# First x on the sync queue, B gathered three pairs sooner, and the base splits in another order

**Profiler page.** The page is one execution under the profiler, slowest core; times in us unless marked ns, Lnnn a source line. Parts: engine busy times, 40 slices in busy tenths (PEclk is TensorE's granted clock), DMA queues, the critical chain, the costliest instruction groups (busy, mean ns, idle before and its releaser), DMA issues.

```text
span 610.7 us, 13500 instructions
## 1 busy us (share of the span) xinstructions
PE 593.5 (97%) x4383; PEld 349.0 (57%) x4384; DVE 471.6 (77%) x1303; ACT 144.7 (24%) x290; POOL 128.5 (21%) x195
## 2 busy tenths in 40 slices
PE   4999999999998999989999999999999999999997
PEld 3344444344433444457767676767676767676773
DVE  3068778878887779698888897879987889887863
ACT  3100000200020002154333523225342325231324
POOL 4010002121111220060022231313131313131312
PEclk9999999999999999999999999999999999999999
DMA  8998998998999987111022222222232223231322
GB/s 264 407 394 315 309 301 293 325 312 301 315 409 402 355 310 254 44 59 39 17 65 90 74 87 71 87 71 91 63 94 68 88 64 97 62 93 60 94 72 86
DMA packets 43427, 106.90 MB, mean 175 GB/s; under 512 B 8450, under 2 KB 17666, under 8 KB 43394
## 3 DMA queue, kind: packets, MB, share of 16 engines
q1 hardware_dynamic: 30914, 76.04, 36.0%
q0 software_dynamic: 6784, 21.51, 10.6%
q10 hardware_dynamic: 5696, 8.95, 4.3%
HBM read 98.09 MB, written 8.39 MB: 174 GB/s over the span
## 4 chain that ended last, share of the span: by engine, by line
PE 86%; DVE 6%; DMA 4%; issue 1%; DVEq 0%; SPq 0%; ACTq 0%; POOL 0%; another core or an unknown queue 0%
PE wide L546 26%; PE bank L653 20%; PE bank L661 10%; PE bank L741 8%; PE wide L724 8%; PE y_wide L577 4%; DVE c_pair L1108 3%; DMA ring<-adapters_dram 3%; PE y_wide L699 3%; PE wide L561 2%; DMA x_in<-x_seq_dram 1%; PE bank L674 1%; PE bank L677 1%; PE bank L673 1%; PE bank L754 1%
## 5 line engine op out<-in xcount | busy, mean ns | idle before, releaser
L546 PE MATMUL wide<-ring,x_in 128*64 128x512 f32 x960 | 209.5, 592 | 1.8 <-DMA ring<-adapters_dram 1.5
L546 PEld LDWEIGHTS wide<-ring,x_in 128*64 128x64 f32 x960 | 73.0, 137 | 126.7 <-issue 126.7
L1306 DVE STREAM_TRANSPOSE x_tok<-xres 32x128 f32<-32x128 f32 x464 | 140.3, 302 | 6.0
L1108 DVE STREAM_TRANSPOSE c_pair<-wide 32x256 f32<-32x256 f32 x240 | 107.1, 446 | 39.5 <-issue 22.1
L955 ACT ACTIVATE act_sb<-wide 128x512 f32<-128x512 f32 x120 | 66.3, 608 | 191.3 <-PE wide L724 191.3
L653 PE MATMUL bank<-c_hi,base_t 128*128 128x512 f32 x384 | 102.3, 390 | 0.0
L430 POOL DMA_INDIRECT xres<-xT_dram,row_in x32 | 34.3, 1073 | 230.1 <-DVE out_sb L1296 226.8
L653 PEld LDWEIGHTS bank<-c_hi,base_t 128*128 128x128 f32 x384 | 71.9, 188 | 15.4
L661 PE MATMUL bank<-c_lo,base_t 128*128 (+1 forms) x256 | 78.0, 390 | 0.0
L468 POOL COPY c_all<-c_pair 128x512 f32 x30 | 19.4, 672 | 213.7 <-DVE c_pair L1108 213.7
L870 ACT ACTIVATE small<-small 128x1 f32<-128x1 f32 x16 | 3.2, 203 | 218.2 <-DVE small L1144 218.2
(11 more groups left out here) (166 smaller groups left out, 605.1 us busy)
## 6 DMA issues: line engine op xcount, KB each, us to landing
ring<-adapters_dram SPq DMA_DIRECT2D x128, 512.0 KB, 5.9
x_in<-x_seq_dram ACTq DMA_DIRECT2D x32, 256.0 KB, 4.9
down_sb<-down_dram SPq DMA_DIRECT2D x32, 128.0 KB
up_raw<-up_dram SPq DMA_DIRECT2D x62, 64.0 KB
ar_sb<-lora_a_router_dram ACTq DMA_DIRECT2D x1, 544.0 KB, 4.3
mix_sb<-mix_dram SPq DMA_DIRECT2D x32, 16.0 KB
xres<-xT_dram,row_in POOLq DMA_INDIRECT x32, 3.4
out_dram<-out_sb,row_out POOLq DMA_INDIRECT x28, 2.9
```

The source lines that it names most:

```text
L546: last = pe.matmul(acc[half][h][z * TOK:(z + 1) * TOK, :], x_in[:, half, z, k, :], ring[:, k, z, h * HALF:(h + 1) * HALF], start=(k == 0), ...
L1108: last = nc.vector.transpose(c_pair[r * SQ:(r + 1) * SQ, :, q * SQ:(q + 1) * SQ], wide[half][q * SQ:(q + 1) * SQ, :, :] .rearrange("p h (k ...
L1306: last = nc.vector.transpose(x1_tok[q * SQ:(q + 1) * SQ, :].rearrange("p (c f) -> p c f", f=P)[:, :, f * SQ:(f + 1) * SQ], xres[f * SQ:(f ...
```

**Old kernel.**

| What | Value |
|---|---|
| median of 3 runs | 611.54 us (610.62 to 611.82) |
| the profiled execution: its own time, its span | 612.55 us, 610.7 us |
| TensorE matmul busy | 593.5 us, 97% of the span |
| VectorE busy | 471.6 us, 77% |
| ScalarE, GpSimd busy | 144.7 us, 128.5 us |
| mean granted TensorE clock | 0.999 of full speed |
| DMA busy share in the first 16 of 40 slices | 8998998998999987 (tenths) |
| chain of waits, ring load behind an idle of TensorE | issued at 173.92 us, landed 15.51 us later |
| chain of waits, around 94.7 to 119.2 us | VectorE: c_pair and hw_lines transposes, a route, c_pair again |
| first row of the ring issued; first pair's matmuls begin | 9.69 us; 18.29 us |

**Task.**

```python
# 32 sequences of 64 tokens, D = 1024, 16 adapters; everything float32
w = L0_cond_weight[adapter_ids]                     # one 1024x1024 matrix for each sequence
c = einsum('bsi,boi->bso', x, w)
# layer 0: base projection and a top-2-of-8 mixture of rank-16 adapters, on c
logits = c @ W_router.T
topk_p, topk_i = top_k(softmax(logits), 2); topk_p /= sum(topk_p)
h = einsum('td,erd->ter', c, lora_A)
x1 = x + c @ W_base.T + b_base + einsum('ter,eor,te->to', h, lora_B, mix_of(topk_p, topk_i)) * 2
# layer 1: a 64x64 matrix per sequence, permuted features, per-head up, gelu, down
t = einsum('bct,bcd->bdt', x1, weights[condition])[:, perm]
out = x1 + (down(gelu(up(t))))[:, unperm]
```

**Change tried.** The first pair's x is loaded on SyncE's queue ahead of the ring, no longer on ScalarE's; ScalarE runs a small copy on `ident` and then the five base copies without waiting for the lists. Of the small gathers of B and of the bias, two now follow each of pairs 1 to 8 rather than 4 to 11. The 16 transposes of `turn_four` become 4 at the end of the third pair of a loop iteration and 12 in the fourth. The rest of tile 4 moves from GpSimd to VectorE, behind `route(14)` and before `out_of_acc(15, 1)`; the waits' counts follow.

```diff
-SPLIT_ORDER = (0, 1, 2, 3, 5, 6, 7)
+SPLIT_ORDER = (0, 1, 2, 4, 3, 5, 6, 7)
-GATHERS = range(PAIRS // 4, PAIRS // 4 + KT)
+GATHERS = {j + 1: (j,) for j in range(KT)}
             def first_pair():
+                for z in range(2):
+                    seq = of_order(2, 0, z, SEQS - 1)
+                    sp.dma_start(x_in[:, 0, z, :, :], x_seq[bass.ds(seq, 1), :, :, :]
+                                 .rearrange("a p k t -> p (a k) t")).then_inc(x_in_in[0], 16)
                 first = of_order(1, 0, 0, IDS - 1)
...
-                if t in GATHERS:
-                    j = t - GATHERS[0]
+                for j in GATHERS.get(t, ()):
                     gather(b_rows[:, j, :], lora_b, perm_sb[:, j:j + 1], b_in)
                     gather(bias[:, j:j + 1], bias_rows, perm_sb[:, j:j + 1], bias_in)
-            pool.wait_ge(base_hi_ok, 5)
-            on_its_own()
-            pool.tensor_tensor(base_t[:, 4, 1, :, :], base_rows[:, 4, :, :], base_t[:, 4, 0, :, :].bitcast(F32),
-                               ALU.subtract).then_inc(base_four_ok, 1)
...
-            act.wait_ge(lists_ok, 1)
-            load_x(0, 0)
+            act.wait_ge(ident_ok, 2)
+            nc.scalar.copy(th, ident[:, 0:1])
             for j in range(SOON):
                 base_copied(j)
+            act.wait_ge(lists_ok, 1)
             load_x(1, 1)
...
-            act.wait_ge(base_four_ok, 1)
+            act.wait_ge(base_ok, 4)
...
-            def turn_four(i):
-                dve.wait_ge(hw_ok, i * 4 + 4)
-                dve.wait_ge(hw_placed, i * 8 + 8)
-                for q in range(P // SQ):
+            def turn_four(i, qs):
+                if qs[0] == 0:
+                    dve.wait_ge(hw_ok, i * 4 + 4)
+                    dve.wait_ge(hw_placed, i * 8 + 8)
+                for q in qs:
...
-                        turn_four(i)
+                        turn_four(i, range(1, 4))
                     route(t, hw_four[:, (n + 1) % 4, :])
+                    if n == 2:
+                        turn_four(i, range(0, 1))
...
             for j in SPLIT_ORDER[0:3]:
                 base_rest(j)
-            seqs = last_seqs(dve)
             hw_turned(PAIRS - 3)
             route(PAIRS - 2)
+            base_rest(SPLIT_ORDER[3])
+            seqs = last_seqs(dve)
             out_of_acc(PAIRS - 1, 1)
-            base_rest(SPLIT_ORDER[3])
+            base_rest(SPLIT_ORDER[4])
             turned(PAIRS - 1)
```

More of the change, by code:

```diff
@@ L217, in build @@
             sem(n) for n in ("ident_ok", "consts", "number_ok", "sorting", "placed_ok", "sorted_done", "order_ok"))
-        base_four_ok = sem("base_four_ok")
         loads_ok, lists_ok, tile_in, tile_turned, hw_turned_ok, hw_placed = (
@@ L824, in step @@
                 if early(g, j, 6) and j == 5:
-                    pe.wait_ge(base_ok, KT - 1)
+                    pe.wait_ge(base_ok, KT)
                 g1, j1 = (g, j - 1) if j >= 1 else (g - 1, STEPS - 1)
@@ L982, in step @@
                 if early(g, j, 1):
-                    act.wait_ge(base_ok, 4)
+                    act.wait_ge(base_ok, 5)
                     act.wait_ge(c_kept, PAIRS * 2)
@@ L990, in step @@
                     up_leading(g, j)
-                    act.wait_ge(base_ok, 5)
+                    act.wait_ge(base_ok, 6)
                     act.wait_ge(hw_t_ok, (PAIRS - BATCHED) * 2)
@@ L1020, in step @@
                     hw_leading(g + 1)
-                    act.wait_ge(base_ok, KT - 1)
+                    act.wait_ge(base_ok, KT)
                     c_leading(g + 1, 0)
@@ L1205, in turn_four @@
                                                    hw_four[r * SQ:(r + 1) * SQ, :, q * SQ:(q + 1) * SQ])
-                last.then_inc(hw_turned_ok, 1)
+                if qs[-1] == P // SQ - 1:
+                    last.then_inc(hw_turned_ok, 1)
             def pair(t, half):
@@ L1282, in result @@
                 if early(g, j, 1):
-                    dve.wait_ge(base_ok, 6)
+                    dve.wait_ge(base_ok, 7)
                 elif not late(g, j, XBUF):
@@ L1315, in step @@
                     route(PAIRS - 1)
-                    base_rest(SPLIT_ORDER[4])
+                    base_rest(SPLIT_ORDER[5])
                     c_rest(g, 0)
@@ L1352, in step @@
                 if early(g, j, 4):
-                    base_rest(SPLIT_ORDER[j + 3])
+                    base_rest(SPLIT_ORDER[j + 4])
                 if j == 5 and not late(g, j, STEPS):
```

**Forecast.** TensorE, busy 97% of the span, was taken to bound the kernel, so only its idle could be earned. The terms 1.0 + 0.4 + 0.5 + 0.8 = 2.7 us gave 608.8 us, range 607.2 to 610.8.

**After the run.** The edit hardly moved the run time (-0.31%).

The changed kernel takes 609.41 us, median of 10 runs (609.07 to 609.99), against 611.29 us for the kernel before, median of 10 runs of the same comparison (610.52 to 613.13). The ratio is 0.9969, 95% interval 0.9961 to 0.9978: faster by 1.9 us. The profiled execution took 609.52 us with a span of 607.5 us.

What follows compares the result with a forecast made beforehand.

Steps and rivals of the forecast that it cites:

- the load of the first pair's x: At the start: x ahead of the ring on one queue lands before the base transposes end, removing TensorE's wait; 1.0 us.
- the ring's first row: At the start: though issued about a microsecond later, behind x, it should also be there when the transposes end.
- The transposes in two parts: In the loop's fourth pair: moving four of 16 VectorE transposes to the pair before cuts TensorE's 0.5 us c_pair wait; 0.4 us.
- The ring's wait: Load around 174 to 189 us: B's gathers now end before it, earning 0.5 of TensorE's 1.5 us of waits.
- The prediction's way to a slower kernel: Pairs 2 to 5: B's gathers delay ring rows; with the inserted split, 612.8 us; slower by over 0.2%: chance 0.05.
- The end of the pairs: Without GpSimd's subtraction route(14) ends 1.2 us or more earlier, removing the 1.0 us hw_four wait; 0.8 us with last router product.
- out_of_acc: At the end of the pairs: starts about where it did, the inserted 1.22 us split being hidden until the last adapter block ends.
- the last router product: At the end of the pairs: now waits 0.8 us for c_pair, and would start some 0.8 us sooner.

**Why the prediction was right, and which of its terms were not.**

The forecast was 608.8 us, a gain of 2.7 us; measured were 609.41 us and a gain of 1.9. Direction, range and the largest term were right; one term had no ground, one was too large, and one cannot be shown.

**The main cause is the load of the first pair's x, put on SyncE's queue ahead of the ring.** On ScalarE's queue x shared the DMA engines with up to eight ring rows of 512 KB and landed 8.06 us after its issue, at 18.25 us. Ahead of the ring it took 5.6 us, landed near 15.9 us and was there before the last base tile was transposed. The first pair began at 18.29 and 18.04 us in two traces with x on ScalarE's queue, and at 16.75 to 17.29 us in the five traces with x first. With x put back on ScalarE's queue, and ScalarE's first copies behind it, the changed kernel took 611.05 instead of 609.41 us; with x alone moved, the kernel before went from 611.06 to 610.16 us. The prediction said 1.0 us for it, and the waits for x in the two traces were 1.0 and 1.1; by the times it is 0.9 to 1.6. ScalarE's earlier copies, the other part of the change at the start, show no gain: with them the first pair began at 16.75 to 17.29 us, with x alone moved at 17.05. In the Trainium skill, "DMA: Bandwidth & Descriptors", section "Queues, rings and completion order", each DMA engine takes turns, packet by packet, between the queues that have work. By that a small load beside a queue full of large ones gets a share and not the front; 8.06 against 5.6 us agrees.

The prediction said that the ring's first row would be issued about a microsecond later and be there all the same. This step missed in part. The row was issued at 11.44 instead of 9.69 us, 1.75 later. In three of the five traces with x first, TensorE then waited 0.6 to 0.7 us for a ring row. It started before 17.1 us even so, since the tiles had ended earlier there. In the other two, the changed kernel's among them, the last base tile ended last.

**The transposes in two parts: predicted 0.4 us, worth nothing.** This is the step that failed. VectorE transposes the mixture weights once in four pairs, and the change moved four of these 16 transposes to the pair before. The prediction read a 0.5 us wait of TensorE for c_pair, in one trace, as the price of 16 in one piece. With them back in one piece the kernel took 609.49 us, 0.08 more, and no trace but that of the kernel before has the wait. It is missing in that one, in the kernel before with x alone moved, and in the kernel before with 16 instead of 8 filler transposes on TensorE ahead of the first pair, all three with 16 transposes in one piece. What it had instead was a pause of VectorE behind those transposes. In the timeline of the kernel before:

```profile
102.11 5.05 DVE L1204 STREAM_TRANSPOSE hw_lines<-hw_four 32x128 f32<-32x128 f32 x16
107.91 0.30 DVE L1135 COPY h_l<-y_wide 128x136 f32<-128x136 f32 x1 [0.76 <-remote]
```

and in that of the kernel with x moved alone, the same two operations without it:

```profile
100.86 5.05 DVE L1207 STREAM_TRANSPOSE hw_lines<-hw_four 32x128 f32<-32x128 f32 x16
105.94 0.30 DVE L1138 COPY h_l<-y_wide 128x136 f32<-128x136 f32 x1
```

The profile puts the end of the 0.76 us down to nothing on this core ("remote"), so its cause is open. Only that execution has it, and it was 1.26 us slower than its kernel's median; how often other executions do is not known.

**The ring's wait: predicted 0.5 us from B's earlier gathers, not shown.** Near 187 to 189 us TensorE waits for a row of the ring. The two pairs around that wait take 31.2 us without one. With B's gathers late they took 33.88, 33.29, 33.13 and 33.26 us; with them early 32.94, 33.85, 33.91 and 33.34. The spread of one kind covers the other. The pause (0.68 with TensorE's refill) and the longest of the late distances against the 33.26 us of the same kernel with a longer filler (0.62) make 1.30 us, about the 1.26 us by which the profiled execution was slow. With the gathers put back the median rose by 0.54 us, with no place for it in the trace. Whether that is the gathers or scatter stays open. The prediction's way to a slower kernel, early gathers that delay ring rows in pairs 2 to 5, did not show either: from 39.83 to 164.52 us the changed kernel's router products, one for each pair, follow each other every 15.59 us, although nearly all of the early gathers, two behind each of pairs 1 to 8, fell into this stretch.

**The end of the pairs: predicted 0.8 us, measured 0.57.** The mechanism was right: GpSimd's subtraction held up VectorE's routing, and TensorE waited for it. Without the subtraction VectorE's tiny operation took 0.29 instead of 1.41 us, and the 1.0 us wait for hw_four, the result of the routing, went. From the router product before to the last one it is 26.34 or 26.35 us in the four traces with this part of the change, and 26.90 to 26.92 in the four without. The size was off in two points. The prediction let out_of_acc, VectorE's copy of the last pair's result into c_tok, start where it did: just before TensorE's turn of hw_four, 0.14 us ahead of it in the kernel before:

```profile
270.72 0.68 DVE L1100 COPY c_tok<-wide 128x512 f32<-128x512 f32 x1
...
270.86 0.44 PE L585 MATMUL bank<-ident,hw_four 128*64 128x128 f32 x4 [0.98 <-DVE hw_four L1155]
```

In fact the inserted split, 1.22 us long, could only start when the route ended at 267.03 us, and out_of_acc began, at 268.16 us, 0.99 us after that turn, so that TensorE waited 0.3 us for c_tok. And the prediction counted on the last router product, which waits 0.8 us for c_pair, starting 0.8 us sooner. The wait did not shrink: the copy into c_pair starts at 270.04 us, as soon as TensorE's transposes end at 270.00, and the wait is this copy's own 0.69 us. With the split put back on GpSimd the time was 609.95 us, 0.54 more.

The start's 1.2 us, the mean of five traces with x first against the two with x late and the short filler, and 0.57 at the end together cover 1.7 of the 1.88 us by which the median time fell, and of the 2.0 us by which the median span did.

**What to carry to other kernels.**

A small load that the first product needs is worth putting in front of the large ones on their own queue: here it landed after 5.6 instead of 8.06 us. The large ones then start later, by 1.75 us here, and in three of five traces one of them became what TensorE waited for. Before a short wait of a trace is put into a sum, compare the profiled execution's own time with the median: 1.3 us too much there meant waits that the change could not earn. When an operation is moved onto an engine to free another, follow what stands behind it there: 0.4 of the microsecond that the move freed went back, most of it as the 0.3 us wait for c_tok.

**What the runs showed of the hardware.**

VectorE's operation with two inputs in SBUF was held until GpSimd's subtraction ended: it ran from 266.61 us for 1.41 us, and the subtraction from 264.69 for 3.31 us, so both ended at 268.0 us. The same operation took 0.23 us in a pair without a subtraction beside it (at 108.44 us of the same trace). The reduction just before, which has one input, took 0.16 us beside the same subtraction, as elsewhere. With the subtraction put back into the changed kernel the operation took 1.41 us again, from 263.86 us, and ended with the subtraction at 265.2 to 265.3. The Trainium skill, "SBUF — State Buffer", section "SBUF: two separate sides", has the port pair that the two engines share as an exclusive lock, held for the whole instruction, also for a VectorE operation with two inputs in SBUF. The trace agrees.

Unexpected was the granted clock. In the runs that list it, 13 of 72 with x on ScalarE's queue had a mean of 0.996 or 0.997, each at 611.95 us or more. Of 49 with x ahead of the ring none was under 0.999. It may be part of why the changed kernel scatters less (its runs spread over 0.9 us, those of the kernel before over 2.6), but not the whole: without any such run the kernel with the split back on GpSimd spread over 2.1 us. The dips stayed when a longer filler took the place of the wait for x (3 of 12 runs), so that wait alone is not their cause, and why x's queue goes with them is open. No profiled execution had one, so where in the kernel they lie is open.
